# Convolution steps of a metaformer kernel: the second attention product's two 16-row matmuls in two row groups of the array and two PSUM banks, with one staging buffer for its factors

## The edit

The factors come out of the TensorE product in seven groups of 16 rows, of which groups 0, 2, 4 and 6 carry data: the first factor twice (rows 0 to 15 and 32 to 47), the second twice (rows 64 to 79 and 96 to 111). For that the staging buffer is 7 instead of 3 groups wide, and there is one of it instead of two. GpSimd fills it with two copies instead of one, and only after the step's product has read it. ScalarE's two copies take 48 rows instead of 16. The two matmuls of L459 read rows 0 to 15 and rows 32 to 47 of `lr`, and write bank 1 and bank 5. The bias addition on VectorE is split in two, one for each bank.

```diff
@@ -48,7 +48,7 @@
 WCH = 8
 XTAIL = 3 * 512
 WORK = 15360 - XTAIL
-POOL_SET = 11
+POOL_SET = 10
 RSQRT_MAGIC = float(0x5F3759DF)
 
 
@@ -114,7 +114,7 @@
         rwB = carve(P)
         twD, twA, twB = carve(P), carve(P), carve(P)
         qq = carve((B + 1) * 64).rearrange("p (b m h t) -> p b m h t", b=B + 1, m=2, h=2)
-        qqs = [carve(96).rearrange("p (h m t) -> p h m t", h=2, m=3) for _ in range(2)]
+        qqs = carve(224).rearrange("p (h m t) -> p h m t", h=2, m=7)
         mu0, rs0, nmr0 = carve(2 * B), carve(2 * B), carve(2 * B)
         xn = [carve(512).rearrange("p (h n) -> p h n", h=2) for _ in range(2)]
         stage = [carve(512), carve(512), cst[:, 0:512], carve(512)]
@@ -437,7 +437,7 @@
                     pe.wait_ge(s_xn, a + 1)
                     pe.wait_ge(s_qs, a + 1)
                     for h in range(2):
-                        last = pe.matmul(bank[5][0:3 * T, 0:N], qqs[p][:, h].rearrange("p m t -> p (m t)"), xn[p][:, h, :],
+                        last = pe.matmul(bank[5][0:7 * T, 0:N], qqs[:, h].rearrange("p m t -> p (m t)"), xn[p][:, h, :],
                                          start=(h == 0), stop=(h == 1))
                     last.then_inc(s_lr, 1)
                 if d is not None:
@@ -456,7 +456,8 @@
 
                     pe.wait_ge(s_lrc, a + 1)
                     for jt in range(2):
-                        last = pe.matmul(bank[1][:, jt * N:(jt + 1) * N], lr[0:T, 1, jt * P:(jt + 1) * P], lr[0:T, 0, :],
+                        at = slice(2 * T * jt, 2 * T * jt + T)
+                        last = pe.matmul(bank[1 if jt == 0 else 5][:, 0:N], lr[at, 1, jt * P:(jt + 1) * P], lr[at, 0, :],
                                          start=True, stop=True)
                     last.then_inc(s_pr, 1)
                 if k is not None:
@@ -623,8 +624,8 @@
                     act.activation(tnT.rearrange("p d k -> p (d k)"), bank[1][:], ACT.Copy).then_inc(s_ttc, 1)
                 if a is not None:
                     act.wait_ge(s_lr, a + 1)
-                    act.activation(lr[0:T, 0, :], bank[5][0:T, 0:N], ACT.Copy)
-                    act.activation(lr[0:T, 1, :], bank[5][2 * T:3 * T, 0:N], ACT.Copy).then_inc(s_lrc, 1)
+                    act.activation(lr[0:3 * T, 0, :], bank[5][0:3 * T, 0:N], ACT.Copy)
+                    act.activation(lr[0:3 * T, 1, :], bank[5][4 * T:7 * T, 0:N], ACT.Copy).then_inc(s_lrc, 1)
                 if k is not None:
                     act.wait_ge(s_cen, k + 1)
                     if d is not None:
@@ -960,7 +961,10 @@
                         split_lo(k, j)
                 if a is not None:
                     dve.wait_ge(s_pr, a + 1)
-                    tt(sig, bank[1][:], const("bs"), ALU.add).then_inc(s_t1, 1)
+                    for jt in range(2):
+                        last = tt(sig[:, jt * N:(jt + 1) * N], bank[1 if jt == 0 else 5][:, 0:N],
+                                  const("bs")[:, jt * N:(jt + 1) * N], ALU.add)
+                    last.then_inc(s_t1, 1)
                 dve.drain()
                 if k is not None:
                     dve.wait_ge(s_var, k + 1)
@@ -1076,7 +1080,7 @@
         def _(pool):
 
             pool.memset(mhalf, -0.5).then_inc(s_r1, 4)
-            for v in (rows[0], rows[1], mrun, qqs[0], qqs[1], qq[:, B], sig, pad[:, :, 0:N + 1], pad[:, :, N + 2:ROW]):
+            for v in (rows[0], rows[1], mrun, qqs, qq[:, B], sig, pad[:, :, 0:N + 1], pad[:, :, N + 2:ROW]):
                 pool.memset(v, 0.0).then_inc(s_half, 1)
             pool.memset(mvh, -0.5).then_inc(s_res, 1)
             pool.iota(pad[:, :, N + 1].bitcast(I32), pattern=[[P, 2]], base=TOK, channel_multiplier=1).then_inc(s_half, 1)
@@ -1097,12 +1101,14 @@
                                               ALU.subtract, ALU.mult)
                 last.then_inc(s_xs[3], 1)
 
-            def stage_qq(b, q):
-                pool.tensor_copy(qqs[q][:, :, 0:3:2, :].rearrange("p h m t -> p m h t"),
-                                 qq[:, bass.ds(b, 1)].rearrange("p b m h t -> p (b m) h t")).then_inc(s_qs, 1)
+            def stage_qq(b):
+                for r in range(2):
+                    last = pool.tensor_copy(qqs[:, :, 2 * r:2 * r + 5:4, :].rearrange("p h m t -> p m h t"),
+                                            qq[:, bass.ds(b, 1)].rearrange("p b m h t -> p (b m) h t"))
+                last.then_inc(s_qs, 1)
 
             pool.wait_ge(s_qq, 1)
-            stage_qq(0, 0)
+            stage_qq(0)
             pool.wait_ge(s_qq, 2)
 
             def scatter(g, p):
@@ -1123,9 +1129,8 @@
                     pool.wait_ge(s_r1c, g + 1)
                     pool.wait_ge(s_sc, 64 * g + 32)
                 if a is not None:
-                    if not first(a):
-                        pool.wait_ge(s_lr, a)
-                    stage_qq(a + 1, q)
+                    pool.wait_ge(s_lr, a + 1)
+                    stage_qq(a + 1)
                 if g is not None:
                     scatter(g, 1 - q)
```

## The program it belongs to

```python
lhs2 = jnp.einsum('bnft,t->bnf', x_tat, W1) @ W2            # [b, n, t]
rhs2 = jnp.einsum('f,bnft->btn', W3, x_tat)                 # [b, t, n]
prod2 = jnp.einsum('bnt,btm->bnm', lhs2, rhs2)              # 256 x 256 per batch, over 16 t
S = jnp.einsum('kj,bij->bik', V_s, jax.nn.sigmoid(prod2 + b_s))
S = _col_softmax(S)
for k in range(cheb.shape[0]):                               # 3
    r = jnp.einsum('mn,bmn,bmft->bnft', cheb[k], S, x)
    out = out + jnp.einsum('bnft,fo->bnot', r, Theta[k])
sg = jax.nn.relu(out)
# temporal convolution of 3 taps, 1x1 residual, relu, norm over channels; x = x + that
# then, token by token: layer norm, router, top 2 of 8 experts (256 -> 1024 -> 256, gelu), norm, gated sum
```

## Baseline

| what | value |
|---|---|
| median of 3 runs | 861.97 us |
| profiled execution, its own time | 865.13 us |
| profiled execution, span | 863.4 us |
| mean granted TensorE clock over the span | 0.959 |
| TensorE busy over the span | 767.6 us (89%) |
| VectorE / ScalarE / GpSimd busy over the span | 596.2 / 441.3 / 320.0 us |
| stretch of the convolution steps, 60 to 343 us: TensorE busy | 280.03 of 283.00 us, granted clock 0.99 |
| same stretch: VectorE / ScalarE / GpSimd busy | 217.49 / 157.46 / 61.26 us |
| stretch of the experts, 370 to 863 us: TensorE busy | 439.50 of 493.00 us, granted clock 0.95 |

### One profiled run, no edit

One profiled execution on the slowest core, in us unless ns is written; L12 is line 12 of the kernel. 1 busy time (PEld: TensorE's weight loads), 2 busy tenths in 40 slices (PEclk: granted clock), 3 DMA queues, 4 the chain that ended last, 5 costly groups with the idle time before them and its releaser, 6 DMA issues.

```text
span 863.4 us, 20539 instructions
## 1 busy us (share of the span) xinstructions
PE 767.6 (89%) x5469; PEld 637.8 (74%) x5470; DVE 596.2 (69%) x1916; ACT 441.3 (51%) x1063; POOL 320.0 (37%) x320
## 2 busy tenths in 40 slices
PE   1869999999999999715999999999999999999991
PEld 1646777777777777514888888888888888888881
DVE  6933787888887888752666666766666666766663
ACT  2315565565555555314566655555556665555550
POOL 4300022233222223331345544455545554445543
PEclk9869999999999999956999999999999999999996
DMA  9000222323332233336232223322333222332322
GB/s 330 10 26 12 89 96 87 92 91 101 108 120 85 85 98 95 103 113 219 39 50 44 48 43 49 49 46 40 49 49 49 44 47 44 49 49 38 48 39 24
DMA packets 45499, 62.51 MB, mean 72 GB/s; under 512 B 4449, under 2 KB 34913, under 8 KB 45217
## 3 DMA queue, kind: packets, MB, share of 16 engines
q1 hardware_dynamic: 29984, 42.11, 16.3%
q0 software_dynamic: 14400, 19.02, 13.6%
q10 hardware_dynamic: 1088, 1.07, 0.4%
HBM read 36.58 MB, written 25.60 MB: 72 GB/s over the span
## 4 chain that ended last, share of the span: by engine, by line
PE 38%; issue 33%; POOL 10%; DMA 8%; DVE 7%; DVEq 1%; POOLq 1%; ACT 1%; SPq 0%; ACTq 0%
PE bank L558 19%; PE bank L541 16%; POOL xbuf L1113 7%; DMA o<-wlo_x,work 4%; DMA work<-xbuf 2%; PE bank L515 2%; DVE work L732 2%; POOL work L1155 1%; DMA wlo_x<-xin 1%; DVE work L708 1%; POOL work L1148 1%; DVE wlo_x L1070 1%; DMA xbuf<-work 1%; DVE work L1065 1%; POOL o L1159 1%
## 5 line engine op out<-in xcount | busy, mean ns | idle before, releaser
L676 ACT ACTIVATE work<-bank,cst 128x256 f32<-128x256 f32 x312 | 152.7, 489 | 182.8 <-PE bank L541 163.3
L558 PE MATMUL bank<-whi,work 128*128 x1248 | 206.7, 273 | 9.6 <-issue 8.0
L541 PE MATMUL bank<-wlo_x,whi 128*128 128x256 bf16 x1248 | 208.0, 274 | 0.0
L1159 POOL DMA_INDIRECT o<-wlo_x,work x78 | 133.5, 1711 | 113.7 <-DVE wlo_x L1070 98.5
L541 PE MATMUL bank<-wlo_x 128*128 128x256 bf16 x624 | 170.8, 274 | 0.0
L558 PE MATMUL bank<-wlo_x,work 128*128 x624 | 170.1, 273 | 0.0
L1041 DVE TENSOR_TENSOR work<-work 128x512 bf16<-128x512 f32 x156 | 105.1, 693 | 80.2 <-ACT work L677 80.2
L677 ACT ACTIVATE work<-bank,cst 128x256 bf16<-128x256 f32 x312 | 154.0, 494 | 0.0
L558 PEld LDWEIGHTS bank<-whi,work 128*128 128x128 bf16 x1248 | 119.2, 98 | 30.5 <-issue 17.1
L541 PEld LDWEIGHTS bank<-wlo_x,whi 128*128 x1248 | 122.7, 98 | 14.6
L1121 POOL TENSOR_TENSOR work<-work 128x2 f32<-128x2 f32 x16 | 12.0, 749 | 219.1 <-DVE work L899 219.1
(11 more groups left out here) (188 smaller groups left out, 1174.0 us busy)
## 6 DMA issues: line engine op xcount, KB each, us to landing
work<-wall SPq DMA_DIRECT2D x48, 256.0 KB, 3.2
work<-xbuf SPq DMA_DIRECT2D x39, 260.0 KB, 2.7
wlo_x<-xin SPq DMA_DIRECT2D x4, 1024.0 KB, 11.4
cst<-wall SPq DMA_DIRECT2D x16, 256.0 KB, 3.1
o<-wlo_x SPq DMA_DIRECT2D x16, 256.0 KB, 2.2
work<-ebc SPq DMA_DIRECT2D x1, 3072.0 KB, 12.3
cst<-pack SPq DMA_DIRECT2D x1, 2033.0 KB, 13.4
o<-wlo_x,work POOLq DMA_INDIRECT x78, 3.9
```

The source lines that it names most:

```text
L541: last = pe.matmul(hp, wt[:, col:col + P], xt[q][:, d, :], start=(n == 0), stop=(n == 5))
L558: last = pe.matmul(bank[6 + a][:, 0:N], ht[p][:, c, a * P:(a + 1) * P], wt[:, col:col + N], start=(n == 0), stop=(n == 3 * FC - 1))
L676: act.activation(hf[j % 2][:, c % 2, :], hp, ACT.Gelu, bias=b)
L1159: pool.indirect_dma_start(out=out, out_offset=bass.IndirectOffsetOnAxis(gi[1 - q][:, a, 1:2].bitcast(U32), 0), in_=yo[:, a, :], in_offset= ...
```

## A guess before measuring

TensorE was taken to set the pace in the 16 convolution steps; 16 x 0.22 = 3.5 us, less about half a microsecond for the wider load, gives 3.0 off 861.97, or 859.0; likeliest 858.6 us, range 855.3 to 862.2.

## Timing with the edit

The edit saved 0.97% of the run time.

The changed kernel took 854.13 us (median of 4 runs, 853.31 to 855.56). The kernel before, run beside it, took 862.82 us. The ratio is 0.9903 (95% interval 0.9879 to 0.9926), so 8.4 us were gained. That is on the forecast side, but more than the 3.4 us that 858.6 us stood for, and beyond the fast end of the range, 855.3 us.

A forecast was written before the change was run, and what follows sets the result against it.

The forecast's parts named there:

- That TensorE sets the pace, and that a shorter product pulls the step forward: In the 16 convolution steps of 18.62 us, TensorE is busy almost without a gap; shorter L459 pulls L469 and VectorE's chain forward.
- Three slots instead of four: At L459, second pass of the first matmul runs beside first pass of the second, saving 0.22 us a step.
- this case (0.44 us a step, 7.0 us, 855.0 us): At L459, both matmuls pair fully: two slots instead of four, saving up to 0.44 us a step; no separate chance given.
- The wider weight load as a small cost: At the factor product, the wider weight load may cost some hundredths of a microsecond, about half a microsecond in all.
- The split addition costs nothing: On VectorE, two bias additions of 0.42 us replace one of 0.69, 0.15 us more, ending before L469's result.
- The later staging and scatters cost nothing: Staging after the product delays GpSimd's scatters by some 3 us in a step of 18.62 us; nothing near waits for them.

## Review

### Why the prediction named the right place and too small a gain

The prediction was 858.6 us, within 855.3 to 862.2; measured were 854.13 us, 0.97% under the kernel before.

**Main cause.** The two 16-row matmuls of the attention product lie in different row groups of the array, and all their passes run in pairs: the product takes 0.70 us instead of 1.12, on a path where TensorE sets the pace. When only that was undone in the changed kernel, the product was back at 1.13 us, the 15 step intervals of the trace took 272.4 instead of 265.2 us, and the ratio to the kernel before was 0.9989 (0.9976 to 1.0002). When only that was added to the kernel before, together with the split bias addition and two more copies on ScalarE, they took 269.2 instead of 274.9 us, and the kernel was 5.8 us faster. So 5.7 to 7.2 of the 9.7 us that left the steps in the trace hang on the row groups. Most of the rest comes from a part that was forecast as a cost: the factor product now has 112 columns instead of 48 and no longer makes TensorE stop around it, which took 3.0 us off the 15 intervals when it was added to late staging, while the late staging by itself cost 0.5. The row groups alone, 5.8 us off 861.97, would have stayed inside the range; the width carried the time beyond its fast end.

**That TensorE sets the pace, and that a shorter product pulls the step forward: right.** With the row groups alone a step went from 18.62 to 18.19 us, 0.43 for the 0.42 that the product lost. VectorE's chain of small operations behind it moved along, since it waits for the variance product that follows. But the chain is close to setting the pace too. It took 4.40 us in a full step of the kernel before, and up to 4.52 in the changed kernel without a longer step. Where it took 4.56 us (late staging alone), 4.60 (late staging with 112 columns) and 4.71 (every second step of the changed kernel with one row group), the step was 0.03, 0.06 and 0.17 us longer than one with an undisturbed chain.

**Three slots instead of four: wrong, and this was one of the two missed steps.** A slot is the time of one pass of 256 columns, 0.22 us. The prediction let only the second pass of the first matmul run beside the first pass of the second, since each matmul has its two passes in order: 0.22 us a step. Narrow windows on the timeline show otherwise. In the changed kernel, a window in the first half of the product and one in the second:

```profile
212.80 0.48 PE L460 MATMUL bank<-work 16*128 16x256 f32 x2
```

```profile
213.12 0.38 PE L460 MATMUL bank<-work 16*128 16x256 f32 x2
```

Both first passes run from the start, and both second passes behind them; all four weight loads are through in 0.30 us, where they took 0.72 in the kernel before. That each matmul has its passes in order doesn't keep the second matmul back. The prediction named this case (0.44 us a step, 7.0 us, 855.0 us), just outside the range that it then gave and as the less likely one; it was the true one, at 0.42.

The Trainium skill says in "TensorE: Matmul & The Clock Gate", Part 3, that matmuls in distinct row groups run concurrently, starting some 4 ns apart, and that each instruction ends in program order. The trace agrees: two records begin at 212.80 us, within a hundredth of a microsecond. By that rule the pair takes the time of one matmul, two slots; in the kernel before, the two passes of the first matmul spanned 0.69 us, and the pair now takes 0.70.

**The wider weight load as a small cost: wrong in sign, the other missed step.** The prediction took half a microsecond off the gain for 112 instead of 48 columns in the factor product, with no row behind it. The load is longer (0.72 against 0.60 us), but it hides behind the matmuls. In the kernel before, with 48 columns, the factor product started 0.53 us after the transposes before it and the next product 0.99 us after that; with 112 columns these are 0.44 and 0.86 us, 0.22 together. With late staging and 64 columns they were 0.53 and 1.01 us, with 80 columns 0.44 and 0.86 us; a step took 18.66 us with 64 and 18.45 with 80. So a product of 48 or 64 columns between products of 128 makes a stop on both sides.

The Trainium skill lists in "TensorEngine Tiling (Array Packing)", Tiling Modes, a 128×64 configuration of the array, and says under Key Properties that "Changing tiling mode (not just tile) drains the TensorE". Products of 48 and 64 columns fit that configuration, those of 80 and 112 don't; the step between 64 and 80 columns agrees. That the hardware chose the mode by the column count isn't seen in a trace; the times are. By this rule the 16-row product pays such a drain as well: the weight loads stand idle 0.55 us before it and 0.33 us before the product behind it, before and after the change. How much of that idle time costs anything isn't separated, and no run here took it away.

**The split addition costs nothing: right for the time.** The two bias additions took 0.74 us instead of 0.69 and ended at 214.42 us, before VectorE could start its chain at 214.53; 0.84 had been reckoned. What wasn't foreseen: in the three kernels with the split addition every second full step has a gap of 0.18 us in VectorE's chain, at the same operation, whether the scatters are issued early or late. It makes the chain 0.1 us longer and was hidden in the changed kernel, whose steps all take 17.93 to 17.97 us once the pipeline is full. Its cause is open.

**The later staging and scatters cost nothing: nearly right.** Alone they gave a ratio of 1.0004 (0.9991 to 1.0017), and 0.03 us more a step. The trace shows where: one small VectorE operation of the chain took 0.32 to 0.33 us instead of 0.16 while GpSimd issued a scatter, and TensorE waited for the chain. The operation was long whenever it started 0.56 to 0.65 us after the scatter's issue (0.96 us) had begun, and then ended 0.93 to 0.96 us after that start, about when the issue was over. That timing ties it to the scatter; a run without the scatters wasn't made. In the changed kernel that operation was long only once in the 16 steps; another one of the chain took 0.28 to 0.31 us instead of 0.18 in every second step, and the chain stayed at 4.45 us, short enough to cost nothing.

**The sum.** A step went from 18.62 to 17.96 us, by 0.66. In the changed kernel with one row group, the steps in which VectorE wasn't held up took 18.39 us: 0.23 less than before without any pairing, of which 0.22 are found around the factor product. The row groups take the other 0.43, the same as when they were added alone. The runs that tried the width on top of late staging show only 0.20 for it, as they have the long VectorE operation in every full step: 18.45 us where 18.39 was possible. Over the 15 intervals of the trace -7.2 - 3.0 + 0.5 = -9.7 us, all that left the steps; the 7.2 us contain the held-up steps of the run with one row group, and the row groups added alone gave 5.7, as the added ScalarE copies took some of it in the first two intervals. The gain in run time, 8.4 us by the ratio with an interval of 6.4 to 10.4, holds the 9.7.

### What to carry to other kernels

Where TensorE sets the pace, two small independent matmuls with few rows are worth a row group each: reckon with full pairing, also for float32 with its two passes, as long as the factors can be had in the second row group without making TensorE wait (here from columns of a product that was made anyway). Look also at products of 64 columns and fewer between full ones: if the weight load before them shows idle time with nothing to wait for, padding them beyond 64 columns can be faster than their small size, and a run with a few columns more is a cheap test. When work is moved on an engine that sets no pace, see what it then runs beside: here moving the scatters made a small VectorE operation twice as long, and whether that cost time hung on 0.1 us of slack. When a price in a sum has a sign only by feel ("a wider load costs a little"), read the idle time around the narrow one first.

### What the runs showed of the hardware that was not expected

- A float32 product with 128 rows and 256 moving columns took no less time with 48 or 64 weight columns than with 80 or 112: 1.06 and 1.08 against 1.02 and 1.03 us for two matmuls, and around it 0.22 to 0.24 us were lost with 48 or 64.
- Two float32 matmuls of 16 rows in different row groups, with a bank each, took 0.70 us together, against 1.12 or 1.13 us in one row group, with one bank or with two.
- A VectorE operation of four columns took 0.30 to 0.38 us instead of 0.16 in all 54 steps, in six kernels, in which it started 0.56 to 0.65 us after GpSimd had begun the issue of an indirect DMA (0.96 us), and 0.15 to 0.17 us when it started 0.52 us after that or earlier.
- One more VectorE instruction in a step (an addition split in two) came with a gap of 0.18 us in VectorE's chain in every second full step, in three kernels of three, and in none of the five without it.
